# Layer-norm work of x split anew between VectorE, ScalarE and GpSimd in a two-block transformer kernel

**Trace summary.** How to read it: one execution, slowest core, us unless ns; L and a number is a source line. 1 busy time by engine, 2 the same in 40 slices (tenths; PEclk the granted TensorE clock), 3 DMA queues, 4 the chain that set the end, 5 groups by cost and what they waited for, 6 DMA issues and landing times.

```text
span 288.9 us, 10146 instructions
## 1 busy us (share of the span) xinstructions
PE 245.2 (85%) x3817; PEld 171.5 (59%) x3817; DVE 218.6 (76%) x456; ACT 216.0 (75%) x399; POOL 136.2 (47%) x286
## 2 busy tenths in 40 slices
PE   1837668998899888998999899998999798888995
PEld 1523445766667566575666666676666465555865
DVE  7887786997878878888889999898997777312323
ACT  5317277896978869789788887888879688899940
POOL 8350723835446154473765838557276163430500
PEclk9985999999999999999999999999999999999999
DMA  6085975543445435453234423334223200000112
GB/s 199 13 191 139 232 149 146 149 113 90 129 120 145 122 82 133 113 136 85 67 108 106 121 58 84 103 96 115 58 74 100 58 5 6 3 2 0 36 51 60
DMA packets 34223, 27.44 MB, mean 95 GB/s; under 512 B 4904, under 2 KB 33920, under 8 KB 34176
## 3 DMA queue, kind: packets, MB, share of 16 engines
q1 hardware_dynamic: 32678, 25.54, 34.2%
q10 hardware_dynamic: 1498, 1.26, 1.8%
HBM read 6.46 MB, written 1.06 MB: 26 GB/s over the span
## 4 chain that ended last, share of the span: by engine, by line
PE 41%; ACT 20%; DVE 12%; issue 12%; POOL 7%; DMA 4%; SPq 1%; ACTq 1%; POOLq 0%; DVEq 0%
PE all_ps L473 8%; PE all_ps L538 6%; ACT probs L751 6%; ACT normed L717 5%; PE keyed_ps L524 5%; POOL parts L1144 4%; PE score_ps L499 4%; PE all_ps L585 4%; PE all_ps L574 3%; PE all_ps L559 3%; DVE rest L934 3%; DVE neg_max L942 3%; ACT parts L731 2%; DVE normed L919 2%; PE all_ps L463 2%
## 5 line engine op out<-in xcount | busy, mean ns | idle before, releaser
L942 DVE TENSOR_REDUCE neg_max<-score_ps 128x8 f32<-128x1024 f32 x96 | 117.3, 1222 | 19.5 <-PE score_ps L499 18.6
L751 ACT ACTIVATE probs<-keyed_ps 128x1024 f32<-128x1024 f32 x96 | 98.4, 1025 | 21.3 <-PE keyed_ps L524 16.8
L538 PE MATMUL all_ps<-probs,values 128*32 128x128 f32 x1536 | 54.6, 277 | 0.8 <-ACT probs L751 0.5
L538 PEld LDWEIGHTS all_ps<-probs,values 128*32 128x32 f32 x1536 | 37.9, 109 | 17.5 <-issue 8.6
L524 PE MATMUL keyed_ps<-stack_q,stack_k 64*128 64x128 bf16 x768 | 37.9, 217 | 8.0 <-ACT probs L751 6.1
L499 PE MATMUL score_ps<-stack_k,stack_q 62*128 62x128 bf16 x768 | 38.2, 219 | 5.3 <-issue 2.5
L1129 POOL CAST max_parts<-neg_max 128x16 bf16<-128x16 f32 x48 | 9.9, 206 | 65.2 <-DVE neg_max L942 65.2
L524 PEld LDWEIGHTS keyed_ps<-stack_q,stack_k 64*128 64x128 bf16 x768 | 23.5, 94 | 18.7 <-ACT probs L751 14.2
L499 PEld LDWEIGHTS score_ps<-stack_k,stack_q 62*128 62x128 bf16 x768 | 23.9, 95 | 15.8 <-issue 10.4
L1112 POOL TENSOR_TENSOR rstd<-var_eps,minus_half 128x4 f32<-128x4 f32 x24 | 24.4, 1017 | 18.2 <-DVE var_eps L907 18.0
L473 PE MATMUL all_ps<-normed_t,w_qk 128*128 128x512 f32 x48 | 28.9, 696 | 0.0
(11 more groups left out here) (112 smaller groups left out, 404.0 us busy)
## 6 DMA issues: line engine op xcount, KB each, us to landing
stack_q<-parts SPq DMA_DIRECT2D x72, 128.0 KB, 2.5
stack_k<-parts SPq DMA_DIRECT2D x66, 128.0 KB, 2.9
gate<-gate_d SPq DMA_DIRECT2D x16, 128.0 KB, 3.2
stack_q<-max_rows SPq DMA_DIRECT2D x96, 4.0 KB
xs<-in_x_dram SPq DMA_DIRECT2D x4, 256.0 KB, 3.2
cs<-in_ctx_dram SPq DMA_DIRECT2D x4, 256.0 KB, 4.3
out_dram<-xs SPq DMA_DIRECT2D x8, 128.0 KB, 1.8
stack_k<-parts ACTq DMA_DIRECT2D x6, 128.0 KB, 3.2
```

The lines of the kernel that those rows point to most:

```text
L538: mm = pe.matmul(ps[QUAD * a:QUAD * (a + 1), c * T:(c + 1) * T], values[:, u // PER % STACKS, u % PER * PAIRS + CP * c + a, 2 * e:2 * e + ...
L751: act.activation(probs[:, n % 3, :], keyed_ps[:, :, :].rearrange("t e n -> t (e n)"), ACT.Exp, scale=float(D) ** -0.5).then_inc(probs_read ...
L942: dve.tensor_reduce(neg_max[:, u % 2, :, CP * c:CP * (c + 1)], score_ps[:, :, :].rearrange("t e (a k) -> t e a k", k=T), AX.X, ALU.max, ne ...
```

**Old kernel.**

| | before |
|---|---|
| time, median of 3 runs | 289.98 us (289.58 to 290.0) |
| the profiled execution: its time, its span | 290.73 us, 288.9 us |
| TensorE busy | 245.2 us (85%) |
| VectorE (DVE) busy | 218.6 us (76%) |
| ScalarE (ACT) busy | 216.0 us (75%) |
| GpSimd (POOL) busy | 136.2 us (47%) |
| mean granted TensorE clock | 0.982 |

**Computes.**

```python
def _ln(x):
    mu = jnp.mean(x, axis=-1, keepdims=True)
    var = jnp.var(x, axis=-1, keepdims=True)
    return (x - mu) * jax.lax.rsqrt(var + LN_EPS)
x_norm = modulate(_ln(x), shift_a, scale_a)          # t * (1 + scale) + shift
q, k, v = jnp.split(x_norm @ W_qkv + b_qkv, 3, axis=-1)
attn_w = jax.nn.softmax(jnp.einsum('bhqd,bhkd->bhqk', q, k) * scale, axis=-1)
x = x + gate_a[:, None] * (attn_out @ W_proj + b_proj)
x = x + cross_attention(_ln(x), _ln(context))
h = jax.nn.gelu(modulate(_ln(x), shift_m, scale_m) @ W_mlp1 + b_mlp1)
x = x + gate_m[:, None] * (h @ W_mlp2 + b_mlp2)
```

**Patch.** It does four things. The step of VectorE that made variance times 1/H plus epsilon is gone; GpSimd adds H times epsilon to the statistics' sum of squares instead, ahead of its inverse root, so the normalised values come out smaller by the root of H, and the modulation's scale (or, in layer 2, the copy behind the transpose) multiplies by that root. Of the four batches of x in groups from the third on, VectorE normalises two, at the end of the tick's row maxima, and ScalarE two. On ScalarE the copy of the turned quotients (`copy_attn_t`) stands ahead of the normalise step. On GpSimd the splitting of the maxima stands between the two steps of k's remainder, not behind both.

```diff
@@ norm_stats, VectorE
-                    dve.wait_ge(stat_step[n], stat_steps[n])
-                stat(n, dve.tensor_scalar(var_eps[:, n, :].rearrange("t (i j) -> t i j", j=2), st[:, :, 2:6:3],
-                                       1.0 / H, EPS[s], ALU.mult, ALU.add))
@@ VectorE, new
+            def normalise_half(g):
+                b0, src, st = batches(g)[0], norm_input(g, 0)[0], norm_input(g, 0)[1]
+                dve.wait_ge(rstd_ready[0], g + 1)
+                dve.wait_ge(normed_ps[0], g)
+                for j in range(PER // 2):
+                    ins = dve.tensor_scalar(normed[:, 0, j, :], src[:, b0 + j, :], st[:, j // 2, 1 + 3 * (j % 2):2 + 3 * (j % 2)],
+                                            rstd[:, 0, j:j + 1], ALU.subtract, ALU.mult)
+                ins.then_inc(x_half_normed, 1)
@@ VectorE's tick, behind row_max(tick + 3, 1), normalise and add_mlp
+                g = front(tick, -10)
+                if g is not None and g > 1:
+                    normalise_half(g)
@@ normalise_act, ScalarE
-                for j in range(PER):
+                for j in range(PER // 2, PER):
@@ ScalarE's tick
-                g = front(tick, -10)
-                if g is not None and g > 1:
-                    normalise_act(g, 0)
                 g = attention(front(tick, -8))
                 if g is not None:
                     first_part(g, 0)
                 if unit(tick - 1):
                     copy_attn_t(tick - 1)
+                g = front(tick, -10)
+                if g is not None and g > 1:
+                    normalise_act(g, 0)
@@ modulate, ScalarE, layer 2
-                                          ps[:, js[0] * T:(js[-1] + 1) * T], ACT.Copy)
+                                          ps[:, js[0] * T:(js[-1] + 1) * T], ACT.Copy, scale=ROOT_H)
@@ scale_up, VectorE
-                dve.tensor_scalar(mod[:, m:m + 3:2, :], mod[:, m:m + 3:2, :], 1.0, None, ALU.add).then_inc(mod_ready, 1)
+                dve.tensor_scalar(mod[:, m:m + 3:2, :], mod[:, m:m + 3:2, :], 1.0, ROOT_H, ALU.add, ALU.mult).then_inc(mod_ready, 1)
@@ inverse_root, GpSimd
-                ins = pool.tensor_tensor(rstd[:, n, :], var_eps[:, n, :], minus_half[:, :], ALU.pow)
-                ins.then_inc(rstd_ready[n], 1)
+                pool.tensor_tensor(var_eps[:, n, :].rearrange("t (i j) -> t i j", j=2), norm_input(g, n)[1][:, :, 2:6:3],
+                                   h_eps[:, min(layer(g), 1), :].rearrange("t (i j) -> t i j", j=2), ALU.add).then_inc(var_ready[n], 1)
+                pool.wait_ge(var_ready[n], nth(g, n) + 1)
+                pool.tensor_tensor(rstd[:, n, :], var_eps[:, n, :], minus_half[:, :], ALU.pow).then_inc(rstd_ready[n], 1)
@@ GpSimd's tick (split_rest is cut in two: split_rest_mid, split_rest_low)
-                    split_rest(g, 1)
+                    split_rest_mid(g_k, 1)
...
                 if unit(tick + 3):
                     split_max(tick + 3)
+                if g_k is not None:
+                    split_rest_low(g_k, 1)
```

More of the change, by code:

```diff
@@ L16 @@
 EPS = (1e-5, 1e-6, 1e-6, 1e-6)
+ROOT_H = 128 ** 0.5
 B, T, H = 16, 128, 128
@@ L111, in build @@
         var_eps, rstd = sb("var_eps", [T, 2, PER]), sb("rstd", [T, 2, PER])
+        h_eps = sb("h_eps", [T, 2, PER])
         neg_mean, offset = sb("neg_mean", [T, 2, PER]), sb("offset", [T, 2, PER])
@@ L160, in build @@
         stat_step = [sem("x_stat_step"), sem("c_stat_step")]
+        var_ready = [sem("x_var_ready"), sem("c_var_ready")]
         rstd_ready = [sem("x_rstd_ready"), sem("c_rstd_ready")]
         normed_ready = [sem("x_normed_ready"), sem("c_normed_ready")]
+        x_half_normed = sem("x_half_normed")
         normed_ps = [sem("x_normed_ps"), sem("c_normed_ps")]
@@ L230, in stat_steps_to @@
         def stat_steps_to(g, n):
-            full = PER // 2 + 1
-            return full * (g + 1) if n == 0 or layer(g) == CROSS0 else full * (B // PER) + nth(g, 1) + 1 - B // PER
+            full = PER // 2
+            return full * (g + 1) if n == 0 or layer(g) == CROSS0 else full * (B // PER)
         def at_tick(tick):
@@ L285, in norm_input, with all_normed @@
             return (cs, c_stats[:, b0 // 2:b1 // 2, :]) if n else (xs, x_stats)
+        def all_normed(eng, g, n):
+            eng.wait_ge(normed_ready[n], nth(g, n) + 1)
+            if n == 0 and g >= 2:
+                eng.wait_ge(x_half_normed, g - 1)
         def q_in_place(eng, g):
@@ L459, in transpose_normed @@
             def transpose_normed(g, n):
-                pe.wait_ge(normed_ready[n], nth(g, n) + 1)
+                all_normed(pe, g, n)
                 ps = take("norm", g, n)
@@ L1090, in _ @@
             pool.memset(zeros[:, :], 0.0).then_inc(consts_ready, 1)
+            pool.memset(h_eps[:, 0, :], H * EPS[0])
+            pool.memset(h_eps[:, 1, :], H * EPS[1])
             pool.memset(minus_half[:, :], -0.5).then_inc(consts_ready, 1)
@@ L1111, in inverse_root @@
                     pool.wait_ge(normed_ready[n], nth(g, n))
-                ins = pool.tensor_tensor(rstd[:, n, :], var_eps[:, n, :], minus_half[:, :], ALU.pow)
-                ins.then_inc(rstd_ready[n], 1)
+                    if n == 0 and g >= 3:
+                        pool.wait_ge(x_half_normed, g - 2)
+                pool.tensor_tensor(var_eps[:, n, :].rearrange("t (i j) -> t i j", j=2), norm_input(g, n)[1][:, :, 2:6:3],
+                                   h_eps[:, min(layer(g), 1), :].rearrange("t (i j) -> t i j", j=2), ALU.add).then_inc(var_ready[n], 1)
+                pool.wait_ge(var_ready[n], nth(g, n) + 1)
+                pool.tensor_tensor(rstd[:, n, :], var_eps[:, n, :], minus_half[:, :], ALU.pow).then_inc(rstd_ready[n], 1)
                 if n in ACT_NORMS and g >= 2:
@@ L1132, in split_max, with rest_step, split_rest_mid @@
                                    ALU.subtract).then_inc(max_split, 1)
-            def split_rest(g, n):
+            def rest_step(g, n):
+                return (q0_split, 0) if g == 0 else (split_ready, 2 * g + n - 2)
+            def split_rest_mid(g, n):
                 m = 2 * g + n
@@ L1140, in split_rest, with split_rest_low @@
                     (q_in_place, k_in_place)[n](pool, g - 2)
-                done, m = (q0_split, 0) if g == 0 else (split_ready, m - 2)
-                pool.tensor_copy(parts[:, g % 2, n, 1, :], rest[:, n, :]).then_inc(done, 1)
+                pool.tensor_copy(parts[:, g % 2, n, 1, :], rest[:, n, :]).then_inc(rest_step(g, n)[0], 1)
+            def split_rest_low(g, n):
+                done, m = rest_step(g, n)
                 pool.wait_ge(done, 2 * m + 1)
@@ L1168, in add_mlp_bias @@
                 pool.wait_ge(gate_b_ready, q + 1)
-                pool.wait_ge(normed_ready[0], GROUPS + q + 1)
+                all_normed(pool, GROUPS + q, 0)
                 pool.tensor_tensor(xs[:, PER * q:PER * (q + 1), :], xs[:, PER * q:PER * (q + 1), :],
@@ L1189, in _ @@
             inverse_root(1, 1)
-            split_rest(0, 0)
+            split_rest_mid(0, 0)
+            split_rest_low(0, 0)
             for tick in range(FIRST, LAST):
@@ L1196, in _ @@
                     add_gated(tick - 2)
-                g = attention(front(tick, -7))
-                if g is not None:
-                    split_rest(g, 1)
+                g_k = attention(front(tick, -7))
+                if g_k is not None:
+                    split_rest_mid(g_k, 1)
                 g = front(tick, -9)
@@ L1213, in _ @@
                 if g is not None:
-                    split_rest(g, 0)
+                    split_rest_mid(g, 0)
+                    split_rest_low(g, 0)
                 if tick == -5:
```

**Predicted.** Once in four ticks a chain through ScalarE, normalising four batches for 1.64 us, was taken to set the pace. Attention groups 2.4 us plus MLP stage 1.6 us made 4.0 us: 290.0 becomes 286.0 us, range 283.4 to 288.9.

**Outcome.** Change in run time: -0.69%.

The changed kernel takes 288.19 us, the median of 15 runs (286.93 to 289.68); the kernel before, run in turn with it, takes 290.38 us (288.76 to 292.44). The ratio is 0.9931, with a 95% interval from 0.9907 to 0.9956: about 2.0 us faster, half of the 4.0 us that were forecast.

The account below looks back on a forecast made before the run.

Parts of the forecast that it names:

- The earlier splitting of the maxima I count as zero.: GpSimd's earlier split of the row maxima: counted as zero gain, since the exponential holds TensorE there as well.
- That mostly meets slack.: GpSimd: offset and the next maxima's split come about 0.8 us later, mostly into slack, except layer 1's gate work.
- I take 0.3 us from each of some eight attention groups.: Attention normalise step: of 0.82 us taken off ScalarE, 0.3 us gained in each of some eight groups, 2.4 us.
- the hand-over of scores and row maxima: On VectorE, unchanged: said to end nearly as late once ScalarE is early, so the full 0.82 us is not counted.
- its gap of 0.64 us: VectorE's wait for the next scores: two new steps of 340 ns, 0.68 us, were said nearly to fit it.
- In the MLP stage half of 1.64 us back in two or three groups, 1.6 us.: MLP stage: VectorE has time to spare, ScalarE's four activations lie on the chain; half their 1.64 us gives about 1.6 us.
- The copy of the quotients: On ScalarE: said to start about 1.3 us earlier, so the output projection no longer waits for it.
- The way to the other side: GpSimd's late inverse root holds VectorE's row maxima 0.5 us in each of 14 groups: 293 us; chance of slower 0.10.
- The variance: One short step VectorE is rid of; on GpSimd about 0.22 us more ahead of the inverse root.

**Why the prediction had the direction and twice the size.**

The prediction was 286.0 us: 2.4 us from attention groups, 1.6 us from the MLP stage, and nothing for GpSimd's part. The change gave 2.0 us (ratio 0.9931, interval 0.9907 to 0.9956). The direction and its mechanism were right; the step that failed is the price of GpSimd's part.

**The main cause.** The gain is ScalarE's relief: VectorE normalises two of x's four batches, so ScalarE's stretch ahead of the next exponential is 0.87 us instead of 1.64 us. With all four batches put back on ScalarE, and all else as changed, the kernel took 291.29 us (ratio to before 1.0034, 1.0003 to 1.0065): no gain is left. With VectorE's two batches and the copy's place kept, and the variance and the maxima as before, it took 285.09 us (ratio 0.9868, 0.9802 to 0.9933): the relief is worth some 4 us, and more than the whole change. The moved maxima take a good part back: with only their place undone, so that GpSimd splits them behind both steps of k's remainder again, the changed kernel took 284.71 us, ratio 0.983 (0.9785 to 0.9874), 1% or about 3 us under the changed kernel.

**"The earlier splitting of the maxima I count as zero."** This is the step that failed: the term was not zero but a loss of about 3 us. The reason given for no gain was right, and shown: against the kernel with only the maxima put back, TensorE's wait for the maxima is 3.3 us shorter (2.0 instead of 5.3) and its wait for the exponential, later in the same tick, 5.0 us longer (9.8 instead of 4.8). But the move has a price, since GpSimd must now wait (0.52 us in the tick looked at) for the second row maximum before it starts the 1.16 us low step of k.

**"That mostly meets slack."** This was said of GpSimd's lateness: offset and maxima about 0.8 us later. It did not meet slack. In cross attention x plus bias stands behind the low step on GpSimd, and VectorE's add waited for it, 2.0 us over the run in 7 waits, where with the maxima put back it was 0.9 us in 2; a normalise tick there mostly fell from 4.40 to 4.14 us only, and to 3.83 us with the maxima put back. The prediction followed the inverse root and the offset and left this reader out. In self attention the gate's work and the next maxima come later, as the prediction said they might; TensorE waited 0.23 us for them, and the tick behind the normalise tick grew from 3.83 to 4.10 us; with the maxima put back it was 3.84. In the first ticks, units 2 to 4 of 48, the changed kernel lost 0.92 us, and with the maxima put back it gained 0.44 us; there TensorE's granted clock was low in the changed kernel alone of the two. So of the price in the traced executions 1.98 us lie in units 5 to 40, steady attention, at full clock in both, and 1.36 us in the first ticks, where the share of the clock stays open.

**"I take 0.3 us from each of some eight attention groups."** The relief itself is larger and the net result smaller. A normalise tick of layer 1 (the one tick in four that normalises x) fell from 4.40 to 3.84 us, 0.56 us; the hand-over of scores and row maxima did not hold it, since VectorE's two steps fitted its gap of 0.64 us as forecast. After the tick behind it gave back 0.27 us, 0.3 us was left, by a cause other than the one named; that this size agrees is luck. Over units 5 to 40 the gain was 1.69 us (2.4 forecast), and 3.67 us with the maxima put back.

**"In the MLP stage half of 1.64 us back in two or three groups, 1.6 us."** The mechanism held, and the size was over: the normalise steps went from 1.64 to 0.87 us, but the gain was 0.30 us in one normalise tick and 0.70 us in another, 1.02 us in all. The last group's step gave nothing: from the last unit's exponential to the end it took 31.60 us before and 31.63 us after, as the chain runs there through TensorE's MLP matmuls.

**The copy of the quotients** was said to start 1.3 us earlier and so to free the output projection. In the step of layer 1 it starts 0.92 us behind the start of the exponential (129.84 less 128.92) and before 2.45 us (130.34 less 127.89), so 1.5 us earlier. The projection gains little by it there: it starts 2.61 us behind the exponential (131.53 less 128.92) and started 2.76 us behind it (130.65 less 127.89), as it stands behind the turn of the late maxima. The copy's place is worth nothing that can be measured in the changed kernel: put back behind the normalise step the kernel took 288.6 us, ratio 0.9938 beside 0.9931.

**The way to the other side** was that GpSimd's late inverse root would hold VectorE's row maxima for 0.5 us in each of 14 groups. (That would be 7 us and some 297 us, not the 293 us given for it.) It did not happen: VectorE's 28 new steps, which need the inverse root, stood idle for 0.0 us over the run, and in the layer 1 step that was looked at the row maximum started without an idle time. The lateness reached TensorE and VectorE's add instead.

**The variance.** The prediction counted it as a short step that VectorE is rid of. Its move to GpSimd matters mainly together with the maxima. Put back on VectorE in the changed kernel it cost 7 us (295.46 us, ratio 1.0188), and the low step of k, moved back by the maxima, then runs at the same time as VectorE's step: that took 0.99 us for four elements a partition in the tick looked at, ended as GpSimd's ended, and had a median of 988 ns. With the maxima put back too, the median was 171 ns and the kernel took 285.09 us. The Trainium skill, SBUF — State Buffer, section Who interferes with whom, says that of a VectorE instruction in a two-port mode, which a tensor_scalar can be, and a GpSimd instruction, the one that issues first keeps the shared ports to its end and the other is blocked altogether, while a tensor_reduce on this chip never is. By that, the trace agrees: the variance ended within 0.02 us of GpSimd's step, and the 96 row maxima, many of them beside GpSimd's work, kept a median of 1.22 us and took 1.23 us at most.

**What to carry to other kernels.**

A move that hastens one result on an engine with a fixed order delays all that stands behind it: list every reader of what is delayed, not only the one chain in mind, before calling it slack. When a wait of TensorE goes, look for the next wait of the same engine; 3.3 us less on one and 5.0 us more on the next is no gain. Undo the parts of a change one at a time: here one part gave about 4 us, one took about 3 us, and one was needed only because of that one.

**What the runs showed of the hardware.**

A VectorE step on 4 elements a partition took 0.99 us instead of 0.17 us beside a GpSimd step, and moving GpSimd's order alone, which brought this about (mean 766 ns instead of 238 ns), made the kernel before 3.2% slower (299.84 us); in its trace most of that loss lay in ticks where TensorE's granted clock was low as well.

TensorE's granted clock fell in the attention stage just behind a stretch in which its work had thinned. In the changed kernel, stretches of 2 us with TensorE's busy time behind the length and the granted clock third from the end:

```profile
54.00:56.00 2.00, 1.03 (x21) 0.74 (x20) 1.72 (x6) 1.51 (x2) 1.92 (x5) 1.00 0.61 182
56.00:58.00 2.00, 2.00 (x41) 1.66 (x39) 2.00 (x5) 1.20 (x4) 1.30 (x6) 0.86 0.81 219
58.00:60.00 2.00, 2.00 (x25) 1.73 (x22) 1.71 (x6) 1.23 (x2) 1.63 (x3) 0.50 0.31 81
74.00:76.00 2.00, 1.07 (x20) 0.66 (x19) 1.71 (x6) 1.51 (x2) 1.92 (x4) 1.00 0.44 138
76.00:78.00 2.00, 1.96 (x51) 1.63 (x51) 1.84 (x5) 1.85 (x5) 1.35 (x6) 1.00 0.71 196
```

The last two show the limit of this: the same thinning at 74 us, 1.07 us busy where it was 1.03 us at 54 us, left the clock at 1.00. A thin stretch by itself is not enough.

With the maxima put back, the first of the same stretches has TensorE busy throughout, and the clock stays whole:

```profile
54.00:56.00 2.00, 2.00 (x51) 1.77 (x52) 2.00 (x7) 1.36 (x5) 1.26 (x6) 1.00 0.76 216
```

The level of 0.50 is 1.2 GHz instead of 2.4 GHz. The traced executions of all five kernels with the early maxima show such a dip between 50 and 65 us, and neither of the two with the maxima put back does, nor the kernel before; the tick of 5.65 us that lies there was 4.68 us before. That the late GpSimd step opens the gap and the gap lowers the clock is a reading that fits these, but not the stretch at 74 us, and it was not tested by itself. Nor does the mean granted clock order the 15 times of the changed kernel: at 0.982 they are 287.02 to 289.1 us, at 0.969 or 0.970 they are 287.82 to 289.68 us.
